# Macaron block on one core: a new order of segments, pipeline stages and PSUM banks

### What does this kernel compute?

```python
x = x + 0.5 * ffn(layernorm(x))        # r * (relu(xk @ Wk.T)**2 @ Wv.T), with token shift
x = x + attn(layernorm(x))             # below
x = x + 0.5 * ffn(layernorm(x))        # the same weights

q = dwconv_silu(hidden @ Wq.T, conv_q) # kernel of 4 taps; k and v the same way
q = l2norm(q) * d ** -0.5; k = l2norm(k)
beta = sigmoid(hidden @ Wb.T)
g = -exp(A_log) * softplus(hidden @ Wa.T + dt_bias)
def step(S, inp):                      # a scan over the 4096 tokens
    S = S * exp(gt)
    S = S + outer(kt, (vt - kt @ S) * bt)
    return S, qt @ S
o = rmsnorm(o) * norm_w * silu(hidden @ Wg.T)
return o @ Wo.T
```

### Which lines change?

The four engines' lists of segments are put in another order, some segments move to the stage before or after, and the PSUM banks are given out anew. The guards of the banks follow from that; one of them is shown, as the others have the same form. ScalarE's switches between its two function tables, which stand in its list, go from four to six in a step. No segment's instructions are changed. The order was chosen by a search in which operations of Pool and VectorE with two operands in SBUF never run at the same time.

```diff
-PS = {"xt1": 3, "yt": 0, "xt3": 0, "r1": 4, "k1": 6, "v1": 6, "r3": 0, "k3": 6, "v3": 5, "wo": 4, "g": 5,
-      "dd": 4, "eq": 1, "ssk": 3, "oss": 0, "gr0": 3, "d0": 1, "gr1": 1, "d1": 1, "gr2": 6, "d2": 1,
-      "gr3": 5, "d3": 0, "t0": 1, "t1": 6, "kc0": 3, "kc1": 4, "qc0": 5, "qc1": 2, "vc0": 2, "vc1": 4,
+PS = {"xt1": 0, "yt": 3, "xt3": 5, "r1": 5, "k1": 6, "v1": 3, "r3": 1, "k3": 5, "v3": 2, "wo": 6, "g": 1,
+      "dd": 5, "eq": 3, "ssk": 6, "oss": 2, "gr0": 3, "d0": 5, "gr1": 6, "d1": 6, "gr2": 5, "d2": 1,
+      "gr3": 1, "d3": 2, "t0": 5, "t1": 1, "kc0": 3, "kc1": 6, "qc0": 0, "qc1": 4, "vc0": 0, "vc1": 4,
...
             def wo(g):
                 pe.wait_ge(s["ot"], g + 1)
-                if g < GROUPS - 3:
-                    pe.wait_ge(s["ck"], 6 * g + 24)
-                    pe.wait_ge(s["tapk"], g + 4)
-                if g == GROUPS - 3:
-                    pe.wait_ge(s["cv"], 6 * g + 18)
-                    pe.wait_ge(s["tapv"], g + 3)
+                if g < GROUPS - 2:
+                    pe.wait_ge(s["gram_used"], 4 * g + 10)
                 if g == GROUPS - 2:
-                    pe.wait_ge(s["e"], g + 2)
+                    pe.wait_ge(s["mt"], 4 * g + 6)
                 if g == GROUPS - 1:
                     pe.wait_ge(s["x2"], g)
                 rows_out(PS["wo"], w["o"], OT, s["wo_ps"])
 
             def turn2(g):
                 pe.wait_ge(s["xn2"], g + 1)
...
             for step in range(GROUPS + 6):
+                on(t_product, step - 5, 3)
+                on(t_product, step - 5, 4)
+                on(t_product, step - 5, 5)
+                on(q_proj, step - 3)
+                on(t_product, step - 5, 6)
+                on(d_product0, step - 5)
+                on(t_product, step - 5, 7)
+                on(decay_sums, step - 4)
+                on(o_squares, step - 6)
+                on(d_product1, step - 5)
+                on(d_product2, step - 5)
+                on(decay_steps, step - 4)
+                on(d_product3, step - 5)
+                on(gram0, step - 4)
+                on(gram1, step - 4)
+                on(gram2, step - 4)
+                on(gram3, step - 4)
                 on(chain, step - 5, 0)
+                on(wo, step - 6)
+                on(chain, step - 5, 1)
+                on(ffn1_r, step - 2)
+                on(chain, step - 5, 2)
+                on(ffn1_v, step - 2)
+                on(turn1, step - 1)
+                on(chain, step - 5, 3)
+                on(gate, step - 3)
                 on(turn3, step - 6)
-                on(ffn1_r, step - 2)
-                on(chain, step - 5, 1)
-                on(ffn1_v, step - 2)
-                on(chain, step - 5, 2)
-                on(gate, step - 3)
-                on(chain, step - 5, 3)
-                on(turn1, step - 1)
-                on(ffn3_r, step - 6)
                 on(chain, step - 5, 4)
+                on(k_squares, step - 3)
                 on(v_proj, step - 3)
                 on(chain, step - 5, 5)
                 on(ffn3_k, step - 6)
+                on(ffn1_k, step - 1)
                 on(chain, step - 5, 6)
-                on(k_squares, step - 3)
-                on(decay_sums, step - 3)
+                on(ffn3_r, step - 6)
+                on(turn2, step - 2)
                 on(chain, step - 5, 7)
-                on(turn2, step - 2)
-                on(ffn1_k, step - 1)
+                on(ffn3_v, step - 6)
                 on(t_product, step - 4, 0)
                 on(t_product, step - 4, 1)
                 on(t_product, step - 4, 2)
-                on(ffn3_v, step - 6)
-                on(t_product, step - 4, 3)
-                on(t_product, step - 4, 4)
                 on(k_proj, step - 2)
-                on(o_squares, step - 5)
-                on(t_product, step - 4, 5)
-                on(d_product0, step - 4)
-                on(t_product, step - 4, 6)
-                on(q_proj, step - 2)
-                on(t_product, step - 4, 7)
-                on(d_product1, step - 4)
-                on(wo, step - 5)
-                on(d_product2, step - 4)
-                on(gram0, step - 3)
-                on(decay_steps, step - 3)
-                on(d_product3, step - 4)
-                on(gram1, step - 3)
-                on(gram2, step - 3)
-                on(gram3, step - 3)
         @block.scalar
         def _(act):
@@ -897,48 +880,50 @@
             act.wait_ge(s["first_in"], 16 * 3)
             af(neg_a[:], a_log, ACT.Exp).then_inc(s["setup_act"], 1)
             act.wait_ge(s["zeroed"], N_ZERO)
-            ln_exp_set()
+            silu_set()
             for step in range(GROUPS + 6):
-                on(k_root, step - 4)
+                on(o_first, step - 6)
                 on(yt, step - 3)
-                on(o_first, step - 6)
-                on(relu1, step - 2)
+                on(square_q, step - 4)
+                on(k_slots, step - 4)
+                on(tap_k, step - 3)
+                on(o_square, step - 6)
+                on(silu_v, step - 4)
+                on(t_out0, step - 5)
+                on(halo1, step - 1)
+                on(tap_q, step - 3)
+                on(t_out1, step - 5)
+                ln_exp_set()
+                on(exp_q, step - 4)
+                on(o_root, step - 6)
+                on(halo3, step - 6)
+                on(exp_d, step - 4)
                 silu_set()
-                on(silu_v, step - 4)
-                on(o_square, step - 6)
-                on(t_out0, step - 5)
-                on(tap_k, step - 3)
+                on(silu_k, step - 3)
                 ln_exp_set()
-                on(o_root, step - 6)
-                on(k_slots, step - 4)
-                on(t_out1, step - 5)
-                on(tap_q, step - 3)
-                on(halo1, step - 1)
-                on(exp_d, step - 4)
-                on(rstd1, step - 1)
+                on(soft_exp, step - 3)
                 on(rstd3, step - 6)
+                on(rstd1, step)
+                silu_set()
+                on(tanh1, step - 2)
                 on(norm3, step - 6)
+                on(xt1, step - 1)
+                on(square_k, step - 3)
                 on(xt3, step - 6)
-                on(soft_exp, step - 3)
+                on(norm1, step)
+                on(silu_q, step - 3)
+                ln_exp_set()
+                on(k_root, step - 3)
+                on(rstd2, step - 2)
                 silu_set()
-                on(silu_q, step - 3)
-                on(tanh1, step - 2)
-                on(norm1, step - 1)
                 on(gate, step - 3)
-                on(halo3, step - 5)
+                on(norm2, step - 2)
+                on(relu3, step - 6)
+                on(relu1, step - 1)
                 on(tanh3, step - 6)
-                on(silu_k, step - 3)
-                on(xt1, step - 1)
-                ln_exp_set()
-                on(rstd2, step - 2)
-                on(square_k, step - 3)
+                on(gates_wide, step - 3)
                 on(tap_v, step - 3)
-                on(gates_wide, step - 3)
-                on(square_q, step - 3)
-                on(norm2, step - 2)
                 on(halo_y, step - 2)
-                on(relu3, step - 6)
-                on(exp_q, step - 3)
         @block.gpsimd
         def _(pool):
@@ -1025,17 +1010,17 @@
             nc.gpsimd.memset(TZ[:], 0.0).then_inc(s["zeroed"], 1)
             pool.wait_ge(s["zeroed"], N_ZERO)
             for step in range(GROUPS + 6):
-                on(square1, step - 2)
+                on(g_diag, step - 4)
                 on(gate_norm, step - 6)
+                on(e_mask, step - 4)
+                on(square3, step - 6)
                 on(v_both, step - 4)
-                on(e_mask, step - 4)
+                on(g_ident, step - 4)
+                on(t_start, step - 3)
                 on(q_decayed, step - 4)
+                on(stat0, step - 3)
+                on(square1, step - 1)
                 on(q_slots, step - 4)
-                on(g_ident, step - 4)
-                on(t_start, step - 4)
-                on(square3, step - 6)
-                on(g_diag, step - 3)
-                on(stat0, step - 3)
                 on(o_sum, step - 5)
                 on(beta_diag, step - 3)
                 on(stat1, step - 3)
@@ -1456,87 +1441,87 @@
             ve.wait_ge(s["first_in"], 16 * 3)
             ve.wait_ge(s["zeroed"], N_ZERO)
             for step in range(GROUPS + 6):
+                on(d_out2, step - 5)
                 on(g_reduce, step - 4)
-                on(d_out1, step - 5)
-                on(gates_in, step - 3)
-                on(x2, step - 6)
-                on(conv_q, step - 3)
-                on(d_out2, step - 5)
-                on(stats3, step - 6)
+                on(stats1, step)
                 on(d_out3, step - 5)
-                on(shift3, step - 6)
+                on(o_norm, step - 6)
                 on(gram0, step - 4)
```

(180 more changed lines are left out.)

### What did one profiled run look like?

One profiled execution on the slowest core, in us unless ns is written; L12 is line 12 of the kernel. 1 busy time (PEld: TensorE's weight loads), 2 busy tenths in 40 slices (PEclk: granted clock), 3 DMA queues, 4 the chain that ended last, 5 costly groups with the idle time before them and its releaser, 6 DMA issues.

```text
span 1768.4 us, 92707 instructions
## 1 busy us (share of the span) xinstructions
PE 1519.7 (86%) x40960; PEld 1242.9 (70%) x40960; DVE 1530.0 (87%) x3975; ACT 1023.4 (58%) x1947; POOL 583.9 (33%) x453
## 2 busy tenths in 40 slices
PE   3878988988898898898988898898889888898875
PEld 2667776777777777777777777777777777776664
DVE  2889899889998988999999989989998999898662
ACT  6756566545656554656555566655565665556533
POOL 0333333234433323433333432423442333343301
PEclk8989999989998988998999899999898999898877
DMA  4000000000000000000000000000000000000000
GB/s 132 1 3 4 16 15 14 5 15 16 16 15 15 4 15 15 15 16 15 3 16 15 15 16 16 9 9 15 15 16 15 11 9 9 9 10 10 10 9 13
DMA packets 21839, 26.46 MB, mean 15 GB/s; under 512 B 2241, under 2 KB 20801, under 8 KB 21441
## 3 DMA queue, kind: packets, MB, share of 16 engines
q1 hardware_dynamic: 21440, 20.54, 3.6%
HBM read 12.14 MB, written 8.39 MB: 12 GB/s over the span
## 4 chain that ended last, share of the span: by engine, by line
DVE 46%; PE 31%; issue 14%; ACT 5%; DVEq 1%; POOL 1%; ACTq 0%; POOLq 0%
PE ps L233 11%; DVE CV L1089 6%; PE ps L242 5%; DVE XR L1076 4%; PE ps L251 4%; DVE TZ L1111 4%; PE ps L408 4%; DVE T L1147 3%; PE ps L476 3%; DVE KD L1352 3%; DVE st L1055 2%; DVE prod L1106 2%; DVE KD L1380 2%; ACT L635 2%; PE ps L392 2%
## 5 line engine op out<-in xcount | busy, mean ns | idle before, releaser
L408 PEld LDWEIGHTS ps<-MV,Z 32*32 32x32 f32 x16384 | 176.1, 112 | 192.6 <-DVE MV L1127 117.3
L408 PE MATMUL ps<-MV,Z 32*32 32x16 f32 x16384 | 203.2, 185 | 114.5 <-DVE MV L1127 96.3
L960 POOL TENSOR_TENSOR XK<-XK 128x512 f32<-128x512 f32 x32 | 38.9, 1215 | 635.3 <-ACT XK L799 635.3
L1089 DVE SCALAR_TENSOR_TENSOR CV<-ps,cw,CV 128x256 f32<-128x256 f32 x576 | 233.0, 475 | 5.9 <-ACT CV L681 5.9
L233 PE MATMUL ps<-w_v_ffn,XK 128*128 128x256 f32 x512 | 171.6, 493 | 4.2 <-DVE KD L1401 2.4
L251 PE MATMUL ps<-WP,KD 32*32 32x64 f32 x8192 | 148.4, 222 | 3.2 <-issue 2.0
L1111 DVE TENSOR_TENSOR TZ<-TZ,prod 128x30 f32<-128x30 f32 (+7 forms) x480 | 142.1, 296 | 6.9
L251 PEld LDWEIGHTS ps<-WP,KD 32*32 32x32 f32 x8192 | 128.9, 109 | 17.8 <-issue 13.0
L233 PEld LDWEIGHTS ps<-w_v_ffn,XK 128*128 128x128 f32 x512 | 119.1, 244 | 27.3 <-issue 3.0
L251 PEld LDWEIGHTS ps<-GK,T 32*32 32x32 f32 x8192 | 89.0, 108 | 69.2 <-issue 42.6
L251 PE MATMUL ps<-KQI,K 64*64 64x48 f32 x4096 | 133.2, 220 | 2.8 <-ACT K L632 2.7
(11 more groups left out here) (139 smaller groups left out, 3605.1 us busy)
## 6 DMA issues: line engine op xcount, KB each, us to landing
X<-in_x SPq DMA_DIRECT2D x32, 256.0 KB, 2.7
out_x<-X SPq DMA_DIRECT2D x32, 256.0 KB, 2.1
KQI<-in_blocks SPq DMA_DIRECT2D x2, 256.0 KB, 4.1
KD<-in_blocks SPq DMA_DIRECT2D x2, 256.0 KB, 4.6
w_r_ffn<-in_wT_r_ffn SPq DMA_DIRECT2D x1, 256.0 KB, 3.3
w_k_ffn<-in_wT_k_ffn SPq DMA_DIRECT2D x1, 256.0 KB, 3.6
w_v_ffn<-in_wT_v_ffn SPq DMA_DIRECT2D x1, 256.0 KB, 4.4
w_k<-in_wT_k SPq DMA_DIRECT2D x1, 256.0 KB, 4.3
```

The costliest lines, as they stand in the source:

```text
L408: last = mm(ps[rows, o:o + C], Z2[g % 2][rows, pk, ab * U:(ab + 1) * U], MV[g % 2][rows, pk, ab, :], start=True, stop=True)
L1089: stt(d4[:, m], src, cw[:, i, m, tap:tap + 1], d4[:, m], ALU.mult, ALU.add).then_inc(signal, 1)
```

### How fast was the old version?

| what | value |
|---|---|
| time, median of 3 runs | 1776.21 us (1775.66 to 1776.98) |
| profiled execution, its own time | 1770.41 us |
| its span | 1768.4 us |
| granted TensorE clock, mean | 0.913 |
| busy TensorE (matmul) | 1519.7 us, 86% |
| busy TensorE (weight load) | 1242.9 us, 70% |
| busy VectorE | 1530.0 us, 87% |
| busy ScalarE | 1023.4 us, 58% |
| busy Pool | 583.9 us, 33% |

### What did the forecast say?

VectorE, busy 48.01 us of a 50.87 us step, was the limit, with TensorE's 45.1 us the next floor. Half the way there gains 2.9 us a step, 81 us over 28 steps: 1695 us, range 1635 to 1772.

### Faster or slower?

Run time went down by 12.7%.

The kernel takes 1553.88 us (median of 4 runs, 1551.22 to 1556.55) where the kernel before took 1776.6 us beside it. The ratio is 0.873, with a 95% interval of 0.868 to 0.878. The forecast was 1695 us, with a range from 1635 to 1772.

A forecast was written before the change was run, and what follows sets the result against it.

The forecast's parts named there:

- The slow operations wait for Pool, and the new order takes that away: VectorE operations reading SBUF alone wait for Pool's tensor operations; reordering keeps them apart, VectorE's work falling to about 44 us.
- 3.9 us a step: VectorE's excess time per step: four times 0.42 for XR, 1.0 for L1166, 1.17 for L1352, from these rows alone.
- TensorE's 45.1 us becomes the floor: In the steady step, VectorE's work falls to about 44 us, so TensorE's busy 45.1 us limits the step.
- Half the way from 50.9 to 45.1, 48.0 us: Steady step, some waits staying: 50.9 to 48.0 us, a gain of 2.9 us a step, 81 us over 28 steps.
- Filling and draining keep their length: Outside the steady stretch: no change in length, as many steps run as before.
- Two more table loads of ScalarE matter only as latency: ScalarE, busy 30.75 us a step, switches tables six times instead of four: two more loads of 1.28 us, only latency.
- The way to a slower time: TensorE's chain behind late ScalarE results; queues lose over 0.6 us a step net, ending near 1795 us; slower: chance 0.16.

### Why the forecast had the right cause and less than half of the gain

The main cause of the measured gain is that Pool hardly holds VectorE up any more. With Pool's two-operand operations cut to 1/32 and the old order otherwise kept, the kernel took 1530.44 us, where the new order took 1553.88: cutting the hold-ups gives all of the gain without any new order. With Pool kept as busy as before, but by copies in place of its products, the old order took 1596.68. With eight 128x512 products of Pool, which nobody uses, added to each step of the new order where VectorE works mostly from SBUF, it took 1743.97 us; with the same eight where VectorE mostly reads PSUM, 1590.45.

- **"The slow operations wait for Pool, and the new order takes that away": right in the main.** The first predicated copy into KD went from 1606 to 438 ns, the mix into XR from 929 to 469. One operation went the other way: the last sum into X takes 1477 ns instead of 692, and is back at 692 when Pool's operations are cut short.
- **"3.9 us a step" of hold-ups: too small.** It was a sum over three kinds of rows. VectorE's busy time fell by 5.6 us a step, from 46.8 to 41.2. Left out were, among others, the second KD copy (1330 to 437 ns) and an operation on two elements per partition, at 1176 ns before and 153 after: before, the one at 741.97 us started just behind a product of Pool (741.90 to 743.18 us) and ended at 743.20.
- **"TensorE's 45.1 us becomes the floor": wrong; this is the mechanism that the forecast missed.** Even all of the way from 50.9 to 45.1 would have been 5.8 us in each of 28 steps and a time near 1614 us, where 1553.88 was measured. Before, TensorE stood idle for 5.9 us a step, waiting for VectorE above all, and was granted 0.92 of its clock on average in the 31 steps, switching between 1.2 and 2.4 GHz; after, it is idle for 1.6 us and is granted 0.99. The same matmuls took 42.8 us a step instead of 45.7. The two groups below, the first before and the second after, are the query projection; before, it stood right behind a wait for VectorE (14.7 us in eight steps), and a matmul took 505 ns instead of 397.

```profile
L242 PE MATMUL ps<-YT,w_q 128*128 128x262 f32 x64 | 22.2, 505 | 14.7 <-DVE X L1175 14.7
```

```profile
L242 PE MATMUL ps<-YT,w_q 128*128 128x262 f32 x64 | 16.3, 397 | 0.0
```

The clock in one such place, in the kernel before: TensorE waits 2.02 us for VectorE until 886.22 us, and from 886.20 to 888.20 us its clock is 0.50, that is 1.2 GHz (in the second line, the third number from the end).

```profile
886.22 3.61 PE L242 MATMUL ps<-YT,w_q 128*128 128x262 f32 x8 [2.02 <-DVE X L1175]
```

```profile
886.20:888.20 2.00, 1.98 (x5) 1.59 (x6) 2.00 (x6) 1.80 (x3) 1.01 (x1) 0.50 0.38 131
```

Not every pause does this: behind one of 2.27 us, until 856.44 us in the same step, the clock stayed at 1.00. Why one does and the other does not is open. That the lower clock goes with the hold-ups is shown: without them the old order has 0.99 as well.

- **"Half the way from 50.9 to 45.1, 48.0 us": wrong, and in microseconds the larger part of the miss.** The step came to 44.4 us, below the floor that was assumed. With TensorE's busy time as measured afterwards, 42.8, half of the way from 50.9 would still have been 46.8. From the mean length of an old step, 51.6 (the row that was read is a step at a clock of 0.97, where the mean is 0.92), the step went 7.2 of the 8.8 us down to 42.8. Over 31 steps that is 224 us, where the forecast had 81 over 28. There was no evidence in the rows for stopping half way; that factor was a guess.
- **"Filling and draining keep their length": right within 4.8 us.**
- **"Two more table loads of ScalarE matter only as latency": right as far as seen.** ScalarE was busy 2.4 us more in a step, and has 5% of the chain that ended last, as before.
- **The way to a slower time** (late results of ScalarE in TensorE's chain) came about only in small: in 400 us of the steady stretch no wait of TensorE's matmuls on ScalarE is listed, but the weight loads of the `d_product` segments waited for it in nine steps, 6.8 us in all; for the old order no such wait is listed.

How much of the 7.2 us a step is VectorE's own 5.6, and how the rest divides between the better clock and waits that no longer add up, was not taken apart by a run. Nor do the runs show that the new order is better in any other way: with Pool's operations cut short the old order took 1530.44 us (one run) and the new one 1552.03.

### What carries over to other kernels?

Where one form of instruction takes very different times on VectorE, lay Pool's timeline beside it: a hold-up like the ones here counts as busy time and appears in no list of waits. Put Pool's work beside VectorE's operations that read PSUM, and do so before looking at TensorE's order; here the hold-ups cost about one eighth of the time. And do not take an engine's busy time as its floor when its clock was reduced by waits that the change removes.

### What did the runs show of the hardware beyond what was expected?

- Pool's one-operand copies hold VectorE up too: with copies in place of Pool's products, an operation on two elements per partition, which had taken 154 ns in the kernel before, took 994 ns and ended with the copy that it met. Three such operations took 153 ns each in the new order.
- VectorE's row statistics, which read one operand from SBUF, were not held up: 412 to 417 ns in every kernel, also beside a product of Pool (the kernel before at 740.68 us).
- The hold-up is not a share of Pool's busy time. 9.5 us of extra products in a step cost VectorE 1.4 us beside operations that mostly read PSUM, and about as much Pool work (8.9 us) cost 6.0 us in the solve. The convolution sums, which read one operand from PSUM, took 472 to 476 ns in every kernel, Pool busy or not.
- Keeping Pool's work together has a price: in the new order some 7 us more in Pool's busy part made the step 6.3 us longer without any hold-up of VectorE.
